# Folded fusing weights in the tokenizer, a two-group layer-norm, and earlier values of batch 0

## The edit

The fusing weights of each level are multiplied with that level's weights or outcomes first (192 columns instead of 64). Per batch one weight tile of 128 rows is stacked: 48 rows of folded level-0 weights, 16 rows of level 2, 64 rows of level 1. The left side holds the 48 transposed patch values and the interpolation constants, so a token tile is one product with K = 128. The 16 level-2 rows of each batch are put into place by eight transfers from `f2`. The output weights are loaded without waiting for the tokens. Statistics are finished first for batches 0 and 1, then for the rest. The six value products of batch 0 move ahead of the loop over the head pairs.

```diff
+            for b in range(B):
+                sp.dma_start(patch_weights[48:64, b, :], f2[16 * b:16 * b + 16, :]).then_inc(t_place, 16)
-            sp.wait_ge(t_h, 16)
             sp.dma_start(wot[:], wo).then_inc(s_wot, 16)
+            sp.wait_ge(t_act, 12)      # stands between wot and the transfers above
...
 tensor engine, levels 1 and 2:
-                    last = pe.matmul(..., e1[:, (b + j) * 64:(b + j + 1) * 64], a1[:], start=True, stop=True)
-                    last = pe.matmul(..., e2[:], a2[:, b + j, :], start=True, stop=True)
+                    last = pe.matmul(..., e1t[:, (b + j) * 64:(b + j + 1) * 64], wf[:, 1, :], start=True, stop=True)
+            pe.matmul(bank[3][:, 0:D], e2t[:], wf[:, 2, :], start=True, stop=True).then_inc(t_pe, 1)
 each half a, after the transposes of level 0:
-                    pe.matmul(bank[k % 4][0:EMB, :], w0[:], g0t[:, b * P:(b + 4) * P], start=True, stop=True)
-                    pe.matmul(bank[k % 4][:, 0:D], ya[:, c0:c0 + P], wfa[:], start=True, stop=False)
-                    pe.matmul(bank[k % 4][:, 0:D], yb[:, c0:c0 + P], wfb[:], start=False, stop=True)
+                pe.wait_ge(t_place, 16 * B)
+                        last = pe.matmul(bank[(first + 2 + i) % 4][:, j * D:(j + 1) * D], patch_rows[:, b + j, a * P:(a + 1) * P],
+                                         patch_weights[:, b + j, :], start=True, stop=True)
...
-            pe.wait_ge(s_wot, 16)      # ahead of the token transposes; now ahead of the loop of batches
             transpose_tokens(0, 0)
+            pe.wait_ge(t_dve, 11)
             ring.copied(0, ring.mark())
...
             ring.copied(0, ready)
+            scores(0, 0, 0)
+            scores(0, 0, 1)
             for m in range(MT):
-                scores(0, 0, m)
+                for j in range(2):
+                    values(0, m, j)
+                    if (m, j) == (1, 0):
+                        scores(0, 0, 2)
...
 vector engine:
+            token_rows(1, 1)
+            for t in range(2 * MT):
+                last = dve.bn_aggr(mv[:, t, :], stats[:, t, :])
+            last.then_inc(ln_var, 1)
...
             normalised(0)
+            token_rows(1, 2)
+            token_rows(1, 3)
             tokens(0)
+            layer_stats([b * MT + 1 for b in range(2, B)]).then_inc(ln_chain, 1)
+            for t in range(2 * MT, NT):
+                last = dve.bn_aggr(mv[:, t, :], stats[:, t, :])
```

More of the change, by code:

```diff
@@ L132, in next, with fused_layer_kernel @@
         return self.n if self.before is None else (b - 1) * self.per_batch + self.before + self.n
-def fused_layer_kernel(nc, xp0, xp1, xp2, txt, W0T, b0, W1T, b1, W2T, b2, WfT, bf, idx0, idx1, idx2,
+def fused_layer_kernel(nc, xp0, xp1, xp2, txt, W0, b0, W1T, b1, W2T, b2, WfT, bf, idx0, idx1, idx2,
                        wqkv, wo, WrT, WiT, bi, WoT, bo, ident_c, tri_c, A1, A2, expert_of,
@@ L173, in fused_layer_kernel @@
         i2 = sb(tk, "i2", [P, G2], I32)
-        g0 = sb(tk, "g0", [P, 2, GP, B * 3])
         g1 = sb(tk, "g1", [P, G1, B * 12])
         g2 = sb(tk, "g2", [P, G2, B * 48])
-        g0b = sb(tk, "g0b", [P, 2, B, GP * 3])
         g1b = sb(tk, "g1b", [P, B, G1 * 12])
         g2b = sb(tk, "g2b", [P, B, G2 * 48])
-        g0t = sb(tk, "g0t", [48, B * P])
         g1t = sb(tk, "g1t", [96, B, P])
         g2t = sb(tk, "g2t", [96, 8, P])
[L183 to L188, removed]
+        w1 = sb(tk, "w1", [96, 2, EMB])
+        w2 = sb(tk, "w2", [96, 8, EMB])
+        w0 = sb(tk, "w0", [EMB, 48])
+        e1t = sb(tk, "e1t", [EMB, B * 64])
+        e2t = sb(tk, "e2t", [EMB, P])
+        f2 = sb(tk, "f2", [P, D])
+        wf = sb(tk, "wf", [EMB, 3, D])
+        bias = sb(tk, "bias", [EMB, 3])
+        bf_bc = sb(tk, "bf_bc", [P, D])
+        g0 = sb(tk, "g0", [P, 2, GP, B * 3])
+        g0b = sb(tk, "g0b", [P, 2, B, GP * 3])
+        patch_rows = sb(tk, "patch_rows", [P, B, TOK_IMG])
+        patch_weights = sb(tk, "patch_weights", [P, B, D])
         tk.close()
@@ L234, in fused_layer_kernel @@
         oT = sb(at, "oT", [P, NPAIR, SEQ])
[L236 to L243, removed]
         at.close()
@@ L275, in fused_layer_kernel @@
         t_grp = sem("patches_regrouped")
-        t_pe, t_ev, t_h = sem("tokenizer_product_ready"), sem("tokenizer_product_copied"), sem("image_tokens_ready")
+        t_pe, t_act, t_dve, t_place = map(sem, (
+            "tokenizer_product_ready", "tokenizer_product_copied_by_scalar", "tokenizer_product_copied_by_vector",
+            "coarse_rows_placed"))
         ln_chain, ln_var, ln_std, ln_rstd = sem("ln_dve_step"), sem("variances_ready"), sem("std_ready"), sem("rstd_ready")
@@ L324, in _ @@
                 sp.dma_start(dst_[:], src).then_inc(s_const, 16)
-            for dst_, src in ((w0, W0T), (w1, W1T), (w2, W2T), (a1, A1), (a2, A2)):
+            for dst_, src in ((w0, W0), (wf, WfT), (w1, W1T), (w2, W2T)):
                 sp.dma_start(dst_[:], src).then_inc(s_tokw, 16)
[L327 to L331, removed]
+            for level, src in enumerate((b0, b1, b2)):
+                sp.dma_start(bias[:, level:level + 1], src).then_inc(s_tokw, 16)
             sp.dma_start(bf_bc[:], bf.broadcast_to([P, D])).then_inc(s_tokw, 16)
+            sp.dma_start(patch_rows[48:64, :, :], A2).then_inc(s_tokw, 16)
+            sp.dma_start(patch_rows[64:P, :, :], A1).then_inc(s_tokw, 16)
             for kt in range(2):
@@ L344, in _ @@
             sp.dma_start(xg[E * REGION:SLOTS, :], spare_rows).then_inc(s_xginit, 16)
-            sp.wait_ge(t_h, 16)
             sp.dma_start(wot[:], wo).then_inc(s_wot, 16)
+            sp.wait_ge(t_act, 12)
+            for b in range(B):
+                sp.dma_start(patch_weights[48:64, b, :], f2[16 * b:16 * b + 16, :]).then_inc(t_place, 16)
+            sp.wait_ge(a_xn, 1)
             sp.dma_start(pads[:], pad_rows).then_inc(s_rpad, 16)
@@ L495, in _ @@
             pe.wait_ge(s_const, 48)
[L497 to L516, removed]
-            last.then_inc(t_pe, 1)
-            k += 1
-            start_product(k, 4)
+            pe.wait_ge(s_tokw, 16 * 10)
+            pe.matmul(bank[0][0:48, 0:D], w0[:], wf[:, 0, :], start=True, stop=True)
@@ new lines, in _ @@
+            for level in range(3):
+                last = pe.matmul(bank[0][:, 256:256 + D], bias[:, level:level + 1].broadcast_to([EMB, P]), wf[:, level, :],
+                                 start=level == 0, stop=level == 2)
+            last.then_inc(t_pe, 1)
+            pe.wait_ge(t_grp, 1)
+            for b in range(0, B, 4):
+                for j in range(4):
+                    last = pe.transpose(bank[1 + b // 4][0:96, j * P:(j + 1) * P], g1b[:, b + j, :], ident[:])
+                last.then_inc(t_pe, 1)
@@ new lines, in _ @@
+            pe.wait_ge(t_act, 3)
+            for kt in range(2):
+                last = pe.matmul(bank[3][0:EMB, :], w1[:, kt, :], g1t[:, :, kt * 64:(kt + 1) * 64],
+                                 start=kt == 0, stop=kt == 1)
+            last.then_inc(t_pe, 1)
+            pe.wait_ge(t_grp, 2)
+            pe.wait_ge(t_dve, 1)
+            for b in range(0, B, 4):
+                for j in range(4):
+                    last = pe.transpose(bank[b // 4][0:96, j * P:(j + 1) * P], g2b[:, b + j, :], ident[:])
+                last.then_inc(t_pe, 1)
@@ L520, in _ @@
+            pe.wait_ge(t_act, 6)
             for kt in range(8):
-                last = pe.matmul(bank[k % 4][:, 0:EMB], g2t[:, kt, :], w2[:, kt, :], start=kt == 0, stop=kt == 7)
+                last = pe.matmul(bank[2][0:EMB, 0:P], w2[:, kt, :], g2t[:, kt, :], start=kt == 0, stop=kt == 7)
             last.then_inc(t_pe, 1)
-            k += 1
-            for b in range(0, B, 2):
-                start_product(k, 5)
+            for i, b in enumerate(range(0, B, 2)):
+                if i == 3:
+                    pe.wait_ge(t_act, 7)
@@ L526, in _ @@
                 for j in range(2):
-                    last = pe.matmul(bank[k % 4][EMB:P, j * TOK_IMG:(j + 1) * TOK_IMG],
-                                     e1[:, (b + j) * 64:(b + j + 1) * 64], a1[:], start=True, stop=True)
+                    last = pe.matmul(bank[(3 + i) % 4][EMB:P, j * D:(j + 1) * D], e1t[:, (b + j) * 64:(b + j + 1) * 64], wf[:, 1, :],
+                                     start=True, stop=True)
                 last.then_inc(t_pe, 1)
[L530 to L537, removed]
+            pe.wait_ge(t_act, 8)
@@ L538, in _ @@
+            pe.matmul(bank[3][:, 0:D], e2t[:], wf[:, 2, :], start=True, stop=True).then_inc(t_pe, 1)
             for a in range(2):
                 pe.wait_ge(t_grp, 3 + a)
-                for b in range(0, B, 4):
-                    start_product(k)
+                first = 2 * a
+                for half in range(2):
+                    if a == 0:
+                        pe.wait_ge(t_act, 9 + half)
+                    else:
+                        pe.wait_ge(t_dve, 3 + half)
                     for j in range(4):
```

(165 more changed lines are left out.)

## What the kernel has to compute

```python
def level(x, idx, W, b, p):                 # p = 1, 2, 4; 16 patches a token
    t = patches(x, p)[:, idx]               # Hilbert order
    return t.reshape(B, -1, 16 * p * p * 3) @ W.T + b     # 256, 64, 16 tokens x 64
outs = [level(x, idx_i, W_i, b_i, p_i) for i in range(3)]
outs = [outs[0]] + [interp_linear(o, 256) for o in outs[1:]]
h = concat(outs, axis=-1) @ Wf.T + bf       # (8, 256, 192)
h = concat([h, txt], axis=1)                # (8, 384, 192)
h = h + attention(layernorm(h), w_qkv, w_o) # 12 heads of 64
h = h + moe_top2(layernorm(h), Wr, Wi, bi, Wo, bo)        # 8 experts, 768 hidden
```

## Baseline

| Measure | Before |
|---|---|
| Median of three runs | 1024.61 us |
| Profiled execution | 1023.16 us |
| Span in its trace | 1021.3 us |
| TensorE products, busy | 896.9 us (88%) |
| VectorE / ScalarE / GpSimd, busy | 573.7 / 446.6 / 322.0 us |
| TensorE's share of the chain that ended last | 74% |
| TensorE busy, 51 to 77 us | 20.55 us at a granted clock of 0.53 |

### Its profile

The page is one execution under the profiler, slowest core; times in us unless marked ns, Lnnn a source line. Parts: engine busy times, 40 slices in busy tenths (PEclk is TensorE's granted clock), DMA queues, the critical chain, the costliest instruction groups (busy, mean ns, idle before and its releaser), DMA issues.

```text
span 1021.3 us, 20097 instructions
## 1 busy us (share of the span) xinstructions
PE 896.9 (88%) x5676; PEld 740.1 (72%) x5677; DVE 573.7 (56%) x1562; ACT 446.6 (44%) x1214; POOL 322.0 (32%) x364
## 2 busy tenths in 40 slices
PE   0588699999999999999999999972599999999995
PEld 0433577777866876877768678752499999999995
DVE  0313458577587578576675875757244445444442
ACT  0501356566376476465564664644222222222221
POOL 6720122132342424324323413333033333333332
PEclk9955699999999999999999999995699999999998
DMA  6920100000000000000000000017122222222221
GB/s 167 227 57 2 54 1 1 1 1 2 23 0 3 21 0 19 4 0 23 0 0 23 0 0 24 2 59 297 51 39 41 40 39 39 43 39 42 39 39 23
DMA packets 29598, 37.91 MB, mean 37 GB/s; under 512 B 5410, under 2 KB 27139, under 8 KB 29187
## 3 DMA queue, kind: packets, MB, share of 16 engines
q1 hardware_dynamic: 17796, 26.12, 9.2%
q0 software_dynamic: 11776, 11.46, 7.3%
HBM read 24.14 MB, written 14.62 MB: 38 GB/s over the span
## 4 chain that ended last, share of the span: by engine, by line
PE 74%; ACT 8%; DVE 6%; issue 4%; POOL 3%; DMA 3%; SPq 1%; DVEq 0%; ACTq 0%; POOLq 0%
PE bank L568 16%; PE bank L764 12%; PE sbank L798 11%; PE bank L622 9%; PE sbank L602 8%; PE bank L630 5%; PE bank L789 4%; ACT pr L891 3%; PE bank L613 3%; ACT pT L877 2%; ACT kT L873 2%; DMA g<-in_xp,i 2%; POOL g L404 2%; PE bank L554 1%; PE bank L555 1%
## 5 line engine op out<-in xcount | busy, mean ns | idle before, releaser
L454 POOL TENSOR_SCALAR pr<-pr,rinv 128x384 f32<-128x384 f32 x96 | 118.4, 1244 | 373.1 <-DVE rinv L1183 360.2
L891 ACT ACTIVATE pr<-sbank,nmax 128x384 f32<-128x384 f32 x288 | 165.3, 586 | 68.1 <-DVE nmax L1179 68.0
L488 POOL DMA_INDIRECT out<-yv,dst x56 | 87.1, 1555 | 208.8 <-DVE yv L1371 191.2
L1179 DVE TENSOR_REDUCE nmax<-sbank 128x2 f32<-128x768 f32 x144 | 133.4, 954 | 13.7 <-PE sbank L602 7.3
L764 PE MATMUL bank<-wih,xT 96*128 x456 | 132.4, 351 | 0.4 <-issue 0.4
L568 PE MATMUL bank<-xb,wq 96*128 96x384 f32 x576 | 130.0, 364 | 1.7 <-DVE xb L1076 1.2
L613 PE MATMUL bank<-ident,pr 128*128 128x128 f32 x864 | 112.8, 276 | 10.0 <-DVE kT L1092 9.2
L568 PEld LDWEIGHTS bank<-xb,wq 96*128 96x128 f32 x576 | 100.1, 196 | 25.8 <-issue 22.0
L798 PE MATMUL sbank<-wo,hT 128*128 x672 | 118.4, 326 | 0.0
L613 PEld LDWEIGHTS bank<-ident,pr 128*128 128x128 f32 x864 | 96.7, 141 | 23.7 <-DVE kT L1092 20.1
L798 PEld LDWEIGHTS sbank<-wo,hT 128*128 128x128 f32 x672 | 111.3, 189 | 0.0
(11 more groups left out here) (154 smaller groups left out, 1205.7 us busy)
## 6 DMA issues: line engine op xcount, KB each, us to landing
xr<-routed_rows SPq DMA_DIRECT2D x58, 97.0 KB, 1.9
wi<-in_WiT SPq DMA_DIRECT2D x1, 4608.0 KB
wo<-in_WoT SPq DMA_DIRECT2D x1, 4608.0 KB, 14.2
out<-h SPq DMA_DIRECT2D x1, 2304.0 KB, 20.7
routed_rows<-in_spare_rows SPq DMA_DIRECT2D x1, 1164.0 KB, 32.9
a<-in_A SPq DMA_DIRECT2D x1, 1024.0 KB, 5.2
out<-yv,dst POOLq DMA_INDIRECT x56, 3.5
oT<-in_wqkv SPq DMA_DIRECT2D x3, 288.0 KB, 7.1
```

The source lines that it names most:

```text
L454: pool.tensor_scalar(pr[p % 2][:, hd, 0, :], pr[p % 2][:, hd, 0, :], rinv[:, p % 2, 0, hd:hd + 1], None, ALU.mult).then_inc(p_norm, 1)
L488: pool.indirect_dma_start(out=out, out_offset=bass.IndirectOffsetOnAxis(ap=dst[u][:, 0:1].bitcast(I32), axis=0), in_=yv[u][:], in_offset=N ...
L891: act.activation(pr[p % 2][:, hd, m, :], sbank[:, half + hd, 0:SEQ], ACT.Exp, bias=nmax[:, p % 2, m, hd:hd + 1], accum_out=rsum[:, p % 2, ...
L1179: dve.tensor_reduce(nmax[:, p % 2, m, :], sbank[:, half:half + 2, 0:SEQ], AX_X, ALU.max, negate=True).then_inc(s_max, 1)
```

## Forecast, written ahead of the run

It took the single chain up to the first scores, dense TensorE products at the half clock, as the bound. Transposes about 26 us earlier and 4 us net from the values sum to 30 us: 994.5 us, range 987 to 1,002.

## Timing with the edit

The kernel now needs 3.4% less time.

The changed kernel takes 989.25 us (median of four runs, 989.11 to 989.76) where the kernel before took 1024.21 us (median of four runs): 35.0 us less, a ratio of 0.9662 with a 95% interval of 0.9645 to 0.9678. The prediction was 994.5 us, with a range of 987 to 1,002.

A forecast was written before the change was run, and what follows sets the result against it.

The forecast's parts named there:

- The main step: Tokenizer ahead of the first scores: TensorE's work is dense at the half clock, so fewer products at 0.94 us mean less time.
- 22 us of products: Both tokenizer halves: eight products of 0.94 us and no level-0 product leave 11 us less per half, 22 in all.
- 3.74 us of waiting for the output weights: Before the token transposes: this wait leaves the path, as the load is issued early and needed only before the loop.
- 2 us of statistics: Tokenizer: the statistics of batch 0 now run beside the last two pairs of products, about 2 us more.
- 2 or 3 us of waiting for the placed rows: Before the token products: the placing lands two or three us after the level-0 rows are copied.
- a start of the transposes near 79 us: End of the tokenizer: token transposes start near 79 us, about 26 us earlier than before.
- The stacked products: Token tiles of each tokenizer half: eight products of 0.94 us, 7.5 us a half.
- The placing of the level-2 rows: Eight small transfers of coarse rows ahead of the token products: estimated to land at about 61 us.
- The placing transfers: Queued behind the bulk loads; strongest adverse case: landing only near 90 us, time about 1,027 us; chance of slower 0.02.
- The values: Batch 0's values, moved into the first softmax wait: about 11 us at half clock, overrunning it, 4 us net gain.

## Afterwards

### Why the prediction was right on the time and wrong on its main reason

The measured 989.25 us lies in the range of 987 to 1,002 us, and the direction and most of the size were right. The main step was not.

**The main cause.** The prediction said that TensorE's work ahead of the scores was dense, at the half clock, so that the number of products set its time, with 0.94 us as the price of one. It took this price as given by the clock alone. It was the price of alternating: every token tile had one product over 128 rows and one over 64 rows, and each change between the two left TensorE's weight loads idle for 0.43 or 0.44 us ahead of the next product. The busy time of the products does not show it, and the granted clock stayed at 0.50 all the while; in the kernel before (products, then weight loads, first; granted clock third from the end):

```profile
65.00:70.00 5.00, 5.00 (x12) 2.77 (x12) 1.75 (x6) 0.00 (x0) 0.00 (x0) 0.50 0.00 0
```

With the number of products unchanged but all of them over 128 rows, the kernel before took 1005.48 us instead of 1024.17 us, and a product took 0.64 us at the half clock and 0.33 us when the clock had risen. In the traces these 32 products took 14.2 us instead of 30.1 us: 32 times the 0.30 us between the two prices at the half clock is 9.6 us of that, and the other 6.4 us came with the risen clock. With one product over 64 rows added to each tile of the changed kernel, the time went from 989.25 to 1009.02 us, and a product took 0.94 us again. About 5 of these 19.8 us are the added products themselves, an estimate from the run with 128 rows throughout, whose sixteen products took 7.1 us a half where the changed kernel's eight take 4.6 to 4.9 us. So the end of the alternation is the largest part of the gain, 15 to 19 of 35 us.

The Trainium skill's page "TensorEngine Tiling (Array Packing)", section Key Properties, says that a change of the tiling mode drains TensorE. The trace agrees: in both kernels that alternate, loads stand idle for 0.43 or 0.44 us ahead of each product, and in the run with 128 rows throughout the loads of the second product show 0.0 us of it. That a drain is the mechanism inside is the page's word; the runs show the cost of alternating.

**The count of products.** With one product of 128 rows a tile and no level-0 products, the kernel before took 998.02 us, 26.1 us less. Removing the alternation alone gave 18.7 us, so halving the count and dropping the level-0 products add 7.4 us by the medians. How much each of the two adds is not shown: in the traces of these two runs the level-0 products took 6.9 us and then nothing, the products of the token tiles 14.2 us and then 7.9 us, but VectorE's additions and statistics then outlast the products. The prediction had put all of its 22 us on products left out, at a fixed price.

**A sum that does not close, and errors that cancelled.** The prediction's terms up to the token transposes were 22 us of products and 3.74 us of waiting for the output weights, less 2 us of statistics and 2 or 3 us of waiting for the placed rows. They make about 21 us; its total uses 26 us, from a start of the transposes near 79 us whose working it does not give. They started at 78.54 us, and that the number fits is luck. The stacked products were put at 7.5 us a half and took 4.6 us in the first and 4.9 us in the second, 5.5 us less in all. The placing of the level-2 rows was estimated to land at 61 us and landed at 63.22 us. A wait of 3.1 us between the halves (67.9 to 71.0 us), 1.2 us in the kernel before, was not foreseen: VectorE takes the last token rows and eight statistics, 2.18 us, before it regroups the second half's patches, whose gathers were there. The last two make 5.3 us.

**The placing transfers.** That they queue behind the bulk loads was right. With the spare rows and the output weights issued behind them, the first products started at 59.70 us instead of 63.27 us, and the time was 984.61 us, 4.6 us less (1 to 8 us by its interval). The Trainium skill's page "DMA: Bandwidth & Descriptors", section Queues, rings and completion order, says that each engine takes the descriptors of one ring in order; the trace agrees: when only the order of issue changed, the transfers landed 6.59 us after their last issue instead of 9.47 us.

**The output weights and the layer-norm.** The prediction took the wait for the output weights, 3.74 us, off the path, and put about 2 us of statistics on it. But in the kernel before that load ran beside the layer-norm's tail: the normalised rows were ready at 103.15 us, so the load alone held the transposes for 1.6 us, until 104.74 us; this is read from the trace, and no run puts that wait back. The tail was the larger part: it took 4.5 us before and 0.8 us after, and with one group again the changed kernel took 993.92 us, 4.7 us more.

**The values.** The prediction expected the values of batch 0 to run at the half clock, overrun the softmax wait, and net 4 us. With the values put back the changed kernel took 995.82 us, so the move is worth 6.6 us. In the changed kernel the clock was at 1.00 by 90 us, the six values took 6.8 us instead of about 11 us and filled the stretch together with the scores between them, and there was hardly an overrun: 9.53 us from the first to the second set of scores against 8.93 us before. With the values put back the wait stood half empty (TensorE busy in 2.32 of 5 us), and the granted clock was at 0.50 from 90 to 100 us.

**The account.** 26.1 us for the products, 4.7 for the grouping, 6.6 for the values and 1.6 for the output weights, less 4.6 for the part of the placing wait that the other order of issue gave back, make 34.4 of the 35.0 us measured. The parts were taken out one at a time, some from the kernel before and some from the changed one, and each has an interval of about 2 to 4 us to either side, so the sum is a check and not a proof that nothing is left. What stays open is why the granted clock did not rise while products of 128 and 64 rows alternated: the busy column shows TensorE at work throughout, and no run here alternates them from a clock that is already at 1.00.

### What to carry to other kernels

Look at the weight-load row before a product's price is taken as fixed: an idle time ahead of every load between products over 64 rows and over more means that the order or the stacking, not the number of products, is what to change. Stacking two contractions into one of 128 rows, or even computing over 128 rows where 64 would do, can be worth more than it saves in products (18.7 us here with no product saved). Fill a softmax wait with products that are independent of it, and issue small transfers that something waits for ahead of bulk loads that nobody needs yet.

### What the hardware showed that was not expected

Products over 128 rows and over 64 rows, alternating, took 0.94 us each, and products over 128 rows alone 0.64 us at the same granted clock, although a product over 64 rows has half the rows. Through 15 us of alternating products the granted clock stayed at 0.50; through products over 128 rows alone it rose within them, and the sixth product of the half, at 64.83 us, took 0.33 us.

Not every change of row count has this price. Weight loads of the kernel before, further on, at a granted clock of 0.50:

```profile
123.69 0.82 PEld L602 LDWEIGHTS sbank<-kT,qT 64*128 64x128 f32 x6 [2.45 <-ACT pr L891]
124.94 1.78 PEld L568 LDWEIGHTS bank<-xb,wq 96*128 96x128 f32 x6 [0.44 <-issue]
127.16 0.82 PEld L602 LDWEIGHTS sbank<-kT,qT 64*128 64x128 f32 x6 [0.44 <-issue]
128.42 1.78 PEld L568 LDWEIGHTS bank<-xb,wq 96*128 96x128 f32 x6 [0.44 <-issue]
130.19 1.45 PEld L613 LDWEIGHTS bank<-ident,pr 128*128 128x128 f32 x9
```

Between scores over 64 rows and projections over 96 rows the loads stand idle for 0.44 us either way (0.25 us at a granted clock of 1.00 in the changed kernel, at 101.64 us); from 96 to 128 rows there is none. Products of 192 columns over 64 rows alone (with 64 output rows) are not dear either: in the changed kernel sixteen instructions, two to a product, took 2.81 us from 45.62 us on at a granted clock of 1.00, 0.35 us a product. So it is the change between 64 rows and more, not a product over 64 rows as such, and the attention steps of both kernels still pay it.

The recorded clock can be wrong. In the run with the added products over 64 rows the record reads 1.00 through the first 130 us, but its eight patch transposes at 54.96 us took 1.90 us, as they do in the kernel before at 0.50, where the run with half the products took 1.05 us for them at 1.00. Two runs of that kernel took 1009.02 and 1009.01 us with mean recorded clocks of 0.945 and 0.975. The durations decide here. The Trainium skill's page "TensorE: Matmul & The Clock Gate", section Seeing it yourself, says that the clock's events in a trace have been seen to be unreliable, and this run agrees.
